# First attention: each row of probabilities is divided by its sum before it is transposed

### Which function is being tuned?

```python
def attention(q, k, v):                      # 16 heads, k and v repeated 4 times
    scores = einsum("bhqd,bhkd->bhqk", q, k) / sqrt(128)
    scores = where(causal, -inf, scores)
    weights = softmax(scores, axis=-1)       # exp(x - max) / sum
    attn = einsum("bhqk,bhkd->bhqd", weights, v)
    return attn_of_all_heads @ w_o
...
x = x + attention_a(layernorm(x)) * silu(block_b(layernorm(x)))   # block_b holds attention_b and the experts
```

### What was edited?

The row sums are inverted tile by tile as soon as the exponential has written them. VectorE multiplies the first five eighths of the tile's columns by the reciprocal in place, and GpSimd the rest; TensorE's turn waits for both. The diagonals, the matmuls with ones, the copy of the row of reciprocals and the multiplication at the end are gone, and ScalarE now only copies the sums over the values out of PSUM.

```diff
+    def split_of(s):
+        return keys_of(s) * 5 // 8
...
-        if s - LAG - 1 in ends:
-            fills.append(("sums", ends[s - LAG - 1], 0))
...
             def turn(s):                                   # TensorE
                 r = rows_of(s)
-                pe.wait_ge(probs, s + 1)
+                pe.wait_ge(share_v, s + 1)
+                pe.wait_ge(share_p, s + 1)
...
             def values(q):                                 # TensorE
...
-                f = fill["sums", q, 0]
-                wait_fill_used(pe, f - NPB)
-                pe.wait_ge(diag_s, q + 1)
-                if with_front(q):
-                    pe.matmul(psP[f % NPB][:, 0:FROWS], G["ones"][0:FROWS, :], diag[0:FROWS, 0:FROWS], start=True, stop=True)
-                pe.matmul(psP[f % NPB][:, FROWS:COLS], G["ones"][0:ROWS, :], diag[0:ROWS, FROWS:COLS], start=True,
-                          stop=True).then_inc(filled, 1)
...
-            def sums(q):                                   # ScalarE
-                lo = 0 if with_front(q) else FROWS
-                wait_filled(act, ("sums", q, 0))
-                if q:
-                    act.wait_ge(o_out, q)
-                act.activation(rsum[:, lo:COLS], psP[fill["sums", q, 0] % NPB][:, lo:COLS], ACT.Copy).then_inc(sums_out, 1)
+            def values_out(q):
+                i, part = divmod(q, NPART)
+                act.wait_ge(pv, q + 1)
+                if i and part == 0:
+                    wait_filled(act, ("out", i - 1, 0))
+                if with_front(q):
+                    act.activation(o[:, :, 0:FRONT], psO[:, 0:FROWS].rearrange("p (h q) -> p h q", h=REP), ACT.Copy)
+                c = FRONT + part * PT * QB
+                dst = o[:, :, c:c + PT * QB].rearrange("p h (i q) -> p h i q", i=PT)
+                act.activation(dst, psO[:, FROWS:COLS].rearrange("p (i h q) -> p h i q", i=PT, h=REP), ACT.Copy).then_inc(o_out, 1)
...
                 if s - LAG - 1 in ends:
-                    sums(ends[s - LAG - 1])
+                    values_out(ends[s - LAG - 1])
...
-            def reciprocals(q): ...                        # VectorE, one for each pair of tiles
-            def scaled(q): ...                             # VectorE, o = psO * rsum
+            def reciprocal(s):
+                r = rows_of(s)
+                dve.wait_ge(probs, s + 1)
+                dve.reciprocal(rr[0:r, s:s + 1], rs[0:r, s:s + 1]).then_inc(recip, 1)
+            def share(s):
+                r = rows_of(s)
+                x = pr[0:r, s % NPR, 0:split_of(s)]
+                dve.wait_ge(recip, s + 1)
+                dve.tensor_scalar(x, x, rr[0:r, s:s + 1], None, ALU.mult).then_inc(share_v, 1)
...
             for s in range(FIRST, END):                    # VectorE
+                if 0 <= s - 1 < S_:
+                    reciprocal(s - 1)
+                    share(s - 1)
...
-                if s - LAG - 2 in ends:
-                    scaled(ends[s - LAG - 2])
...
-                if s - LAG in ends:
-                    reciprocals(ends[s - LAG])
...
-            def diagonal(q): ...                           # GpSimd
+            def share(s):
+                r = rows_of(s)
+                x = pr[0:r, s % NPR, split_of(s):keys_of(s)]
+                pool.wait_ge(recip, s + 1)
+                pool.tensor_scalar(x, x, rr[0:r, s:s + 1], None, ALU.mult).then_inc(share_p, 1)
...
             for s in range(FIRST, END):                    # GpSimd
+                if 0 <= s - 1 < S_:
+                    share(s - 1)
...
-                if s - LAG in ends:
-                    diagonal(ends[s - LAG])
```

More of the change, by code:

```diff
@@ L337, in layer0_attentions @@
         nm, rs, rr = S.sb("nm", [P, 2 * NPR]), S.sb("rs", [P, S_]), S.sb("rr", [P, S_])
-        diag, rsum = S.sb("diag", [P, COLS]), S.sb("rsum", [P, COLS])
         o, woraw = S.sb("o", [P, REP, NS]), S.sb("woraw", [P, REP, HID])
@@ L366, in layer0_attentions @@
         filled, pt_hi, pt_lo = S.sem("filled"), S.sem("pt_hi"), S.sem("pt_lo")
-        recip, diag_s, sums_out = S.sem("recip"), S.sem("diag"), S.sem("sums_out")
+        recip, share_v, share_p = S.sem("recip"), S.sem("share_v"), S.sem("share_p")
         pv, o_out, wo_in, added = S.sem("pv"), S.sem("o_out"), S.sem("wo_in"), S.sem("added")
@@ L471, in wait_fill_used @@
                 eng.wait_ge(pt_lo, batch_no[fills[i]] + 1)
-            elif kind == "sums":
-                eng.wait_ge(sums_out, x + 1)
             elif kind == "heads":
@@ L926, in low @@
                                       ALU.subtract).then_inc(pt_lo, 1)
-            def reciprocals(q):
-                s = last_of[q]
+            def reciprocal(s):
+                r = rows_of(s)
                 dve.wait_ge(probs, s + 1)
[L931 to L949, removed]
+                dve.reciprocal(rr[0:r, s:s + 1], rs[0:r, s:s + 1]).then_inc(recip, 1)
[4 more added lines that the diff above has]
+                dve.tensor_scalar(x, x, rr[0:r, s:s + 1], None, ALU.mult).then_inc(share_v, 1)
             def add_out(i):
```

### What did one profiled run look like?

The page is one execution under the profiler, slowest core; times in us unless marked ns, Lnnn a source line. Parts: engine busy times, 40 slices in busy tenths (PEclk is TensorE's granted clock), DMA queues, the critical chain, the costliest instruction groups (busy, mean ns, idle before and its releaser), DMA issues. The chain is left out here.

```text
span 583.8 us, 10056 instructions; the slowest of 8 cores (577.6 to 583.8 us)
## 1 busy us (share of the span) xinstructions
PE 517.2 (89%) x3300; PEld 459.3 (79%) x3300; DVE 374.5 (64%) x1040; ACT 308.4 (53%) x781; POOL 250.5 (43%) x318
## 2 busy tenths in 40 slices
PE   2867999999899999999898978997999994889985
PEld 2656979899798888888777867987899993467773
DVE  5866686676676877858856425734788655366451
ACT  2665676574795877758736424323843331034561
POOL 1246496363575865846652014422322322124450
PEclk9989999999999999989899989997999998699997
DMA  6661000301502003000010106799868730000000
GB/s 159 158 188 54 2 1 2 91 1 38 162 2 91 2 1 90 2 18 20 1 37 1 37 1 239 259 166 223 311 215 263 218 91 1 0 2 1 1 2 15
DMA packets 24439, 46.21 MB, mean 79 GB/s; under 512 B 3507, under 2 KB 17229, under 8 KB 24389
## 3 DMA queue, kind: packets, MB, share of 16 engines
q1 hardware_dynamic: 24389, 45.58, 27.1%
HBM read 45.35 MB, written 0.22 MB: 78 GB/s over the span
## 5 line engine op out<-in xcount | busy, mean ns | idle before, releaser
L1926 POOL TENSOR_TENSOR e_gl<-e_gf,e_gh 128x212 fp32r<-128x212 f32 x56 | 36.7, 656 | 102.2 <-ACT e_gh L1807 102.2
L755 ACT ACTIVATE l_pth<-l_psP 128x480 fp32r<-128x480 f32 (+2 forms) x104 | 50.6, 536 | 41.3 <-PE l_psP L597 41.2
L747 ACT ACTIVATE l_pr<-l_pr,l_nm 120x964 f32<-120x964 f32 (+4 forms) x56 | 56.0, 1001 | 25.6 <-DVE l_nm L919 25.1
L925 DVE TENSOR_TENSOR l_ptl<-l_psP,l_pth 128x480 fp32r<-128x480 f32 (+2 forms) x104 | 59.6, 611 | 7.5 <-ACT l_pth L755 7.4
L65 PE MATMUL l_psO<-l_pth,l_vh 128*128 128x240 f32 (+1 forms) x192 | 58.1, 303 | 1.9 <-DVE l_ptl L925 1.9
L919 DVE CUSTOM_DVE_ANT_0 l_pr<-l_psS,g_mask 120x964 f32<-120x964 f32 (+3 forms) x48 | 55.2, 1150 | 6.1 <-PE l_psS L67 6.0
L65 PE MATMUL l_psS<-l_kh,l_qh 128*120 128x512 f32 (+4 forms) x104 | 43.1, 414 | 14.6 <-DVE l_nm L919 13.2
L67 PE MATMUL l_psO<-l_pth,l_vl 128*128 128x240 f32 (+1 forms) x192 | 54.5, 284 | 0.0
L66 PE MATMUL l_psO<-l_ptl,l_vh 128*128 128x240 f32 (+1 forms) x192 | 54.5, 284 | 0.0
L1095 POOL TENSOR_SCALAR l_diag<-g_ident,l_rr 120x120 f32<-120x120 f32 x48 | 27.6, 586 | 59.1 <-DVE l_rr L934 52.9
L1727 PE MATMUL e_psU<-g_xt,g_w_raw 128*128 128x212 f32 x224 | 46.3, 352 | 7.2 <-DVE e_gf L1863 5.3
(11 more groups left out here) (254 smaller groups left out, 1465.2 us busy)
## 6 DMA issues: line engine op xcount, KB each, us to landing
g_w_raw<-in_w_experts SPq DMA_DIRECT2D x14, 768.0 KB, 5.6
e_w_more<-in_w_experts SPq DMA_DIRECT2D x14, 768.0 KB, 5.5
c_w_raw<-in_w_experts SPq DMA_DIRECT2D x8, 384.0 KB, 6.5
c_raw<-in_w_qkv_c SPq DMA_DIRECT2D x8, 328.0 KB, 5.8
l_wraw<-in_w_qkv_b SPq DMA_DIRECT2D x4, 512.0 KB, 4.4
l_woraw<-in_w_o_b SPq DMA_DIRECT2D x4, 512.0 KB, 5.3
l_wraw<-in_w_qkv_a SPq DMA_DIRECT2D x4, 512.0 KB, 6.4
l_woraw<-in_w_o_a SPq DMA_DIRECT2D x4, 512.0 KB, 3.8
```

Source lines behind the costliest of these rows:

```text
L747: act.activation(x, x, ACT.Exp, scale=-1.0, bias=nm[0:r, c:c + 1], accum_out=rs[0:r, s:s + 1]).then_inc(probs, 1)
L755: act.activation(split_probs(pth, s, b), bank_of(s, b), ACT.Copy).then_inc(pt_hi, 1)
L925: dve.tensor_tensor(split_probs(ptl, s, b), bank_of(s, b), split_probs(pth, s, b).bitcast(F32), ALU.subtract).then_inc(pt_lo, 1)
L1926: pool.tensor_tensor(gl[:, n % G4, :], gf[:, n % G4, :], gh[:, n % G4, :].bitcast(F32), ALU.subtract).then_inc(g_lo, 1)
```

### How long did it take before?

| what | value |
|---|---|
| median of three runs | 586.2 us |
| the profiled execution, its own time | 585.63 us |
| its span on the slowest core | 583.8 us (cores: 577.6 to 583.8) |
| granted TensorE clock, mean of each core | 0.959 to 0.972 of full speed |
| TensorE busy | 517.2 us, 89% |
| VectorE busy | 374.5 us, 64% |
| ScalarE busy | 308.4 us, 53% |
| GpSimd busy | 250.5 us, 43% |
| ScalarE exponentials (L747), 56 and their accumulator reads | mask step of 1024 columns 1.21 us, exponential 1.15 us and read 0.19 us |

### What did the forecast say?

The prediction took TensorE as nearly full in the first attention stage, with VectorE having about a fifth left. From 586.2 us it took 7 gained and added 10 lost: 589.0 us, range 579.5 to 602.

### Did it help?

Slower: a run takes 6.1% more time than it did.

The changed kernel took 623.6 us (median of four executions, 619.29 to 661.94) against 586.23 us of the kernel before: a ratio of 1.0613, 95% interval 1.0544 to 1.0682, so 6.1% slower. The profiled execution took 621.75 us, with a span of 619.8 us on its slowest core. Some executions of any kernel show one die at a lower granted clock and are left out of all ratios, which leaves a single execution, and so no interval, for the kernel without VectorE's multiplication.

A forecast was written before the change was run, and what follows sets the result against it.

The forecast's parts named there:

- Net VectorE time, some 30 us: First attention stage: VectorE loses 14 us of scalings and grouped reciprocals, gains 36 us of multiplications and 8 us for reciprocals and fronts.
- the 0.75 us taken for each of them: Estimated time of each of VectorE's 48 multiplications over 560 to 640 columns, set from a 256-column tensor_scalar of 0.41 us.
- GpSimd some 1.3 us a tile: GpSimd swaps its 0.59 us diagonals for an estimated 1.3 us a tile, beside its rotation sums and low halves.
- TensorE gains 7 us from the matmuls with ones that go: First attention stage: 24 products of ones with the diagonals, 13.8 us busy, leave TensorE; about half counted, 7 us gained.
- 1 to 2 us for late GpSimd shares: Charge for GpSimd's parts of the multiplication coming late: 1 to 2 us of the 10 us lost.
- 10 us lost: Total charged for the serial loop in tiles lacking slack, VectorE near full in groups 4 to 7, and late GpSimd shares.
- The loop of mask, exponential, reciprocal and share: Serial loop of about 3.6 us before the next tile; charged about 0.4 us in half of the tiles that lack slack.
- The 7.4 us of waiting on the row minimum: TensorE's existing wait on the row minimum, cited as a sign that the serial loop would cost time.
- VectorE's fullness: Groups 4 to 7, with statistics on VectorE: charged 4 to 5 us as VectorE nears full.
- The turn uses a share one tile later, so everything stays hidden.: Strongest way to a faster kernel: added work stays hidden, only the 7 us gain counts, about 580 us; faster given 0.33.

### Why was the prediction wrong?

The forecast was 589 us, slower by 0.5%, with a range up to 602; measured were 623.6 us, slower by 6.1%. The direction held, the size did not. The main cause of the measured outcome: the two multiplications put VectorE and, more than VectorE, GpSimd into the path of every tile, and TensorE, which in the attention stage had been busy 292.7 of 314.7 us, waits for them. Its time without work in that stage rose by 33 us, and the work itself ran at a lower clock. With both multiplications left out and all else of the change kept, the kernel took 0.9965 of the time before (0.9928 to 1.0001).

**Net VectorE time, some 30 us.** Near: the engine's busy time rose by 35 us, and its 48 large multiplications took 37.3 us where 36 was forecast. But the 0.75 us taken for each of them came out by luck. Where GpSimd was not in the way they took 0.51 to 0.55 us; the mean of 0.78 us has the time in it for which they were held up beside GpSimd's instructions, which the forecast did not consider.

**GpSimd some 1.3 us a tile.** Right: 1.34 us on average.

**TensorE gains 7 us from the matmuls with ones that go.** In the kernel without multiplications TensorE's busy time in the stage was 10.9 us less than before, but only about 2 us (0.35%, not clear of the noise) arrived at the end, since TensorE's wait on VectorE's row minimum, ahead of the next scores, rose there from 13.2 to 20.3 us. What of the change's other parts made that wait longer, VectorE's wait for the exponential or ScalarE's hold at its copy, was not separated.

**"1 to 2 us for late GpSimd shares", within "10 us lost".** A share is an engine's part of a tile's multiplication. This is the step that failed. The waits at the transposes, which did not exist before, were 18.9 us. GpSimd works its program in order, and in six of the eight groups the rotation sums and the four low halves of the values (2.8 to 3.1 us), in four of the six also the low half of the next weights, 4.5 to 7.0 us in all, stand ahead of a share. Before, GpSimd's lateness was harmless: it wrote diagonals that were used once for two or three tiles, had idled 59 us ahead of them, and TensorE had no wait at the matmuls that used them. The forecast added 1.3 us a tile to an average, and saw an engine at 36 of 50 us; it should have laid out GpSimd's program for the step of each group in which this work meets. Three runs show it. With GpSimd's multiplication alone left out the ratio was 1.0207 (1.0068 to 1.0346) instead of 1.0613. With VectorE's alone left out the waits stayed, 19.3 us, and the kernel took 616.25 us in a single execution. With the low halves moved one step later, behind the share that they held up, and all work kept, the kernel took 608.3 us: 14 us back. It was not more because the low halves then held up the next tile's share; 11.8 us of waits at the transposes were left.

**The loop of mask, exponential, reciprocal and share as the main charge.** Its terms, 1.2, 1.35 and 0.9 us, add up to 3.45 and not to 3.6, which matters little. The 7.4 us of waiting on the row minimum that it started from was that of one form of the scores; over all forms it was 13.2. The loop and VectorE's fullness were charged with some 8 to 9 us. VectorE's part costs more than that, but comes second: without GpSimd's multiplication about 14 us stayed (1.0207 against 0.9965), with TensorE's wait on the row minimum at 32.0 us. But the loop as such is not shown. With VectorE's multiplication moved behind the mask step the wait on the row minimum fell by 6 us, and the kernel was no faster, 1.0726 against 1.0613 with intervals that overlap, since TensorE then waited for the multiplication at the transposes. Here the added work on VectorE, on which two waits of TensorE hang, cost at one of them or the other.

**What the forecast did not price: the clock.** The busy time of TensorE in the stage was 281.8 us with both multiplications left out and 293.6 us with them, for the same matmuls; the granted clock was 0.98 and 0.94. So of the 39 us between the two stages (309.3 and 348.4 us), 27 are waits and 12 are matmuls that ran slower. Behind the wait at the transposes that ended at 259.96 us the clock was 0.50 for 4 us, and behind a wait of 4.40 us on the row minimum 0.57 for 6.8 us. The Trainium skill, "TensorE: Matmul & The Clock Gate", section "Part 1: The HAM clock gate", tells of a lower state of this clock, 1.2 GHz, after TensorE has been idle, and of 2.4 GHz when it is busy; the trace agrees in that the 0.50 is the lower of the two and came behind idle time. But not every wait did it: behind one of 2.8 us that ended at 308.24 us the clock stayed at 1.00, and so it did behind two of 2.3 and 2.2 us.

**"The turn uses a share one tile later, so everything stays hidden."** That way to a faster kernel, at 580 us, held at the transposes of 49 of the 56 tiles, where VectorE and GpSimd had a step in hand. It failed in 7 tiles, which paid 18.9 us, and it left out the row minimum, where the waits grew from 13.2 to 25.9 us.

What stays open: with the low halves and ScalarE's copy moved one step later and VectorE's multiplication behind the mask step, the kernel was still at 1.0299 (1.0228 to 1.0369). Whether the rest is a matter of order too, or needs less work on the two engines, was not settled.

### What carries over to other kernels?

Work moved to an engine with idle time is priced at the step where that engine is fullest, not by its average: write down what its program holds ahead of the new instruction in each step of the cycle, and compare it with the slack that its consumer has. Work that several tiles share (here one diagonal for two or three tiles, behind the sums) was late without harm; the same division done for each tile, ahead of the transposes, has a deadline in each tile. Moving the work that stands in the way by one step helps only as far as the next step has room for it. And where TensorE is nearly always busy, new waits can cost themselves and then a slower clock behind some of them: here 12 us on top of 27.

### What did the runs show of the hardware?

VectorE's multiplication of a tile in place waits for a GpSimd instruction that is already running. Kernel after, timeline:

```profile
...
265.73 2.39 POOL L1059 TENSOR_TENSOR l_wl<-l_wraw,l_wh 128x1024 fp32r<-128x1024 f32 x1
...
265.85 2.58 DVE L935 TENSOR_SCALAR l_pr<-l_pr,l_rr 120x565 f32<-120x565 f32 x1
```

565 columns took 0.52 us where GpSimd was idle; here 2.58, and it ended at 268.43 us, 0.31 us after GpSimd's instruction (265.73 + 2.39 = 268.12). In the same way five multiplications of 640 columns took 1.40 to 1.42 us, each begun about 0.2 us into one of GpSimd's rotation sums. In the forms of 640 and 602 columns the means were 0.84 and 0.72 us against 0.55 and 0.53 undisturbed. GpSimd pays as well: its 384 columns took 1.24 us on average with VectorE's multiplication left out, and 1.48 with it. The Trainium skill, "SBUF — State Buffer", section "Who interferes with whom", says that a VectorE instruction in a mode that uses both of its ports, which this kind can enter, and a GpSimd instruction take one shared pair of ports in turn, each for its whole length; by that rule the two parts of a tile do not run side by side. The trace agrees in kind, in both directions; how exactly the one waits for the end of the other it does not show, since 0.31 us is less than the 0.52 us of an undisturbed multiplication.

A mean clock of a whole kernel hides where it fell: 0.940 against 0.965 looks small, but it was 0.50 to 0.59 for some 4 to 7 us behind single waits.
